# A graph-layer loop on one core: each engine's steps in another order, with one more step of lag

**Profiler page.** How to read it: one execution, slowest core, us unless ns; L and a number is a source line. 1 busy time by engine, 2 the same in 40 slices (tenths; PEclk the granted TensorE clock), 3 DMA queues, 4 the chain that set the end, 5 groups by cost and what they waited for, 6 DMA issues and landing times. The chain is left out here.

```text
span 3875.1 us, 84863 instructions
## 1 busy us (share of the span) xinstructions
PE 2972.4 (77%) x32489; PEld 2620.6 (68%) x32489; DVE 2655.6 (69%) x5210; ACT 1043.3 (27%) x2421; POOL 2074.6 (54%) x1914
## 2 busy tenths in 40 slices
PE   4899177887877877787877877777877877759990
PEld 4899066666666766666666766666666766659990
DVE  7755376676676676676676677676676677659984
ACT  0000133333333333333333333333333333310000
POOL 8600577666666666666666666666666665000002
PEclk9999988888888887887887887887888888879995
DMA  6000333333333333333333333333333333145640
GB/s 270 16 0 0 97 85 98 82 91 88 84 85 92 86 87 89 83 93 85 84 89 88 86 90 86 85 93 82 86 93 82 86 93 77 42 173 225 248 190 12
DMA packets 147819, 368.18 MB, mean 95 GB/s; under 512 B 79024, under 2 KB 79024, under 8 KB 143984
## 3 DMA queue, kind: packets, MB, share of 16 engines
q1 hardware_dynamic: 75652, 197.17, 16.3%
q0 software_dynamic: 69504, 164.37, 16.2%
q10 hardware_dynamic: 2284, 1.33, 0.1%
HBM read 258.14 MB, written 104.59 MB: 94 GB/s over the span
## 5 line engine op out<-in xcount | busy, mean ns | idle before, releaser
L676 POOL DMA_INDIRECT slot<-table,gidx x1616 | 1617.1, 1001 | 515.5 <-issue 491.5
L774 PE MATMUL route<-parts,oh_r 128*128 128x148 bf16 x16160 | 1194.3, 239 | 6.4 <-DVE parts L1038 6.4
L774 PEld LDWEIGHTS route<-parts,oh_r 128*128 128x128 bf16 x16160 | 1168.3, 103 | 27.5 <-issue 19.4
L934 DVE TENSOR_SCALAR oh_r<-iota_r,spot 128x1280 bf16<-128x1280 f16 x1616 | 770.9, 550 | 57.4 <-PE route L774 55.5
L817 ACT ACTIVATE routed<-route 128x444 bf16<-128x444 f32 (+1 forms) x808 | 386.7, 479 | 1019.3 <-PE route L774 1015.0
L685 POOL DMA_INDIRECT perm<-routed,sidx x202 | 276.2, 1368 | 615.5 <-ACT routed L817 453.8
L714 PE MATMUL gate<-w,hid 97*128 97x96 f32 x1616 | 260.8, 313 | 256.5 <-DVE val L1019 256.5
L714 PEld LDWEIGHTS gate<-w,hid 97*128 97x128 f32 x1616 | 229.5, 219 | 267.5 <-issue 267.5
L1339 PE MATMUL acc<-rows,onehot 128*128 128x147 bf16 x4080 | 331.2, 245 | 37.1 <-DVE onehot L1323 37.0
L1339 PEld LDWEIGHTS acc<-rows,onehot 128*128 128x128 bf16 x4080 | 330.8, 175 | 37.5 <-issue 37.2
L745 PEld LDWEIGHTS rank<-oh_b,lowered 128*128 128x128 bf16 x101 | 10.6, 105 | 453.5 <-DVE oh_b L899 452.9
(11 more groups left out here) (217 smaller groups left out, 3528.9 us busy)
## 6 DMA issues: line engine op xcount, KB each, us to landing
rows<-perm SPq DMA_DIRECT2D x26, 2960.0 KB, 10.5
oh_t<-dst_row SPq DMA_DIRECT2D x101, 512.0 KB, 4.6
attr<-in_edge_attr SPq DMA_DIRECT2D x101, 320.0 KB, 3.7
slot<-table,gidx POOLq DMA_INDIRECT x1616
perm<-zeros SPq DMA_DIRECT2D x28, 740.0 KB, 15.8
perm<-routed,sidx POOLq DMA_INDIRECT x202
table<-tab SPq DMA_DIRECT2D x3, 676.0 KB, 4.7
gidx<-src_pid SPq DMA_DIRECT2D x101, 8.0 KB, 4.2
```

The source lines that it names most:

```text
L676: e.indirect_dma_start(out=slot[:, s, g, :], out_offset=None, in_=table0, in_offset=bass.IndirectOffsetOnAxis(ap=gidx[:, s, g:g + 1], axis ...
L774: mm = e.matmul(route[:, phase % 2, RC * (j - a):RC * (j - a + 1)], oh_r[:, GR * g + q, j, :], parts[:, s % 2, GR * g + q, :], start=(q == ...
L934: oh = e.tensor_scalar(oh_r[:, c], iota_r[:, :, :], spot[:, s % 2, c:c + 1], None, ALU.is_equal)
```

**Timings so far.**

| what | value |
|---|---|
| median of 3 runs | 3877.59 us |
| the profiled execution, its own time | 3876.93 us |
| its span | 3875.1 us, 84863 instructions |
| PE (TensorE matmul) busy | 2972.4 us, 77% |
| DVE (VectorE) busy | 2655.6 us, 69% |
| POOL (GpSimd) busy | 2074.6 us, 54% |
| ACT (ScalarE) busy | 1043.3 us, 27% |
| q1, q0 (DMA), share of 16 engines | 16.3%, 16.2% |

**Task.**

```python
# layer 0
norm = deg_inv_sqrt[row] * deg_inv_sqrt[col]
out  = segment_sum(x[row] * norm[:, None], col)
x    = layernorm(x + out)
# layer 1 (h is x; H = 48, R = 40, emb rows of 32)
gate  = silu(edge_attr @ W1.T + b1) @ W2.T + b2
gate += sum(emb[z[src]] * (emb[z[dst]] @ adaptW.T), -1, keepdims=True)
cw    = where(dist < 6, 0.5 * (cos(pi * dist / 6) + 1), 0)
msg   = gate * h[dst] * (cw * node_mult[dst])[:, None]
agg   = segment_sum(msg, src) / clip(segment_sum(node_mult[dst], src), 1e-8)[:, None]
x     = layernorm(x + layernorm(h + agg) * gamma + beta)
```

**Modification.** The engines' lists in `over_tiles` get another order, and most entries of the second part one more step of lag: those of TensorE 4 in place of 3 and 5 in place of 4, those of VectorE 5 in place of 3, and `normalize` 2 in place of 1; `ranks` keeps 3 and goes behind the second half of the routing. So that parts can stand apart in a list, `edges` is cut into `index` and `weigh`, `window` into three, `buckets` loses `places`, `messages` becomes `keys`, `product`, `less_high` and `less_middle`, `route_onehots` and the wait of `routes` on `split_ok` go by halves, and `put_routed` takes a range of phases. The operations of a tile, their shapes and the buffers are the same.

```diff
--- before.py
+++ after.py
@@ -637,15 +637,16 @@
             with nc.Block() as block:
                 @block.sync
                 def _(e):
-                    def edges(i, s):
-                        t = U * i + s
-                        cols = bass.ds(t * G, G)
+                    def index(i, s):
                         if since(i, s, U):
                             e.wait_ge(gathered[s], 16 * G * i)
-                        e.dma_start(gidx[:, s, :], src_pid[:, cols]).then_inc(index_in[s], 16)
+                        e.dma_start(gidx[:, s, :], src_pid[:, bass.ds((U * i + s) * G, G)]).then_inc(index_in[s], 16)
+
+                    def weigh(i, s):
+                        t = U * i + s
                         if since(i, s, U):
                             e.wait_ge(val_ok, 2 * (t - U + 1))
-                        e.dma_start(weight[:, s, :], weights[:, cols]).then_inc(weight_in[s], 16)
+                        e.dma_start(weight[:, s, :], weights[:, bass.ds(t * G, G)]).then_inc(weight_in[s], 16)
 
                     def load(i, s):
...
                     with when(e, 1):
-                        over_tiles(e, NT, U, (edges, 0), (load, 3), (rows, 3))
+                        over_tiles(e, NT, U, (index, 0), (load, 4), (rows, 4), (weigh, 4))
...
                     with when(e, 1):
-                        over_tiles(e, NT, U, (gather, 0), (scatter, 5))
+                        over_tiles(e, NT, U, (gather, 0), (scatter, 6))
...
                     def routes(g):
                         def step(i, s):
                             t = U * i + s
-                            if g == 0:
-                                e.wait_ge(split_ok, 3 * (t + 1))
+                            e.wait_ge(split_ok, 3 * t + g + 2)
                             e.wait_ge(ohr, NG * t + g + 1)
                             for phase, (a, b) in enumerate(PHASES):
...
                     with when(e, 1):
                         e.wait_ge(ones_ok, 1)
-                        over_tiles(e, NT, U, (layer1(0), 3), (ranks, 3), (routes(0), 4), (layer1(1), 3),
-                                   (rows_of_groups, 3), (routes(1), 4), (pick(0), 3), (layer2(0), 3), (pick(1), 3),
-                                   (layer2(1), 3), (total, 0))
+                        over_tiles(e, NT, U, (layer1(0), 4), (pick(0), 4), (layer2(0), 4), (pick(1), 4),
+                                   (layer1(1), 4), (routes(0), 5), (layer2(1), 4), (rows_of_groups, 4),
+                                   (routes(1), 5), (ranks, 3), (total, 0))
...
-                    def put_routed(g):
+                    def put_routed(g, first, last):
                         def step(i, s):
                             t = U * i + s
                             if g == 0 and since(i, s, 2):
                                 e.wait_ge(scattered[s % 2], 16 * NG * pair_of(i, s))
-                            for phase, (a, b) in enumerate(PHASES):
+                            for phase in range(first, last):
+                                a, b = PHASES[phase]
                                 e.wait_ge(routing, NPH * (NG * t + g) + phase + 1)
...
-                    def window(i, s):
+                    def window_high(i, s):
                         if s % 2 == 0 and not is_last(i, s):
                             return
...
                                      of_pair[:, 1:3, 0:EM], ACT.Copy).then_inc(win_h, 1)
                         e.activation(win[:, even, 0:C], hm[:, :], ACT.Copy).then_inc(win_h, 1)
+
+                    def window_middle(i, s):
+                        if s % 2 == 0 and not is_last(i, s):
+                            return
+                        k = pair_of(i, s)
+                        even = s // 2 * 2
                         e.wait_ge(win_r, k + 1)
                         e.activation(win[:, even, AT[1]:AT[1] + C], hm[:, :], ACT.Copy).then_inc(win_m, 1)
+
+                    def window_halves(i, s):
+                        if s % 2 == 0 and not is_last(i, s):
+                            return
+                        k = pair_of(i, s)
+                        even = s // 2 * 2
                         e.wait_ge(win_h, 4 * (k + 1))
                         e.wait_ge(win_m, k + 1)
...
                     with when(e, 1):
-                        over_tiles(e, NT, U, (take_sums, 1), (silu(0), 3), (put_routed(0), 4), (silu(1), 3),
-                                   (window, 1), (put_routed(1), 4), (put_got(0), 3), (put_high(0), 3),
-                                   (put_got(1), 3), (put_high(1), 3), (put_middle(0), 3), (put_middle(1), 3))
+                        over_tiles(e, NT, U, (take_sums, 1), (silu(0), 4), (put_got(0), 4), (put_got(1), 4), (silu(1), 4),
+                                   (put_routed(0, 0, NPH), 5), (window_high, 1), (put_high(0), 4),
+                                   (put_routed(1, 0, 2), 5), (window_middle, 1), (put_middle(0), 4),
+                                   (put_high(1), 4), (put_routed(1, 2, NPH), 5), (window_halves, 1),
...
                         e.tensor_tensor(oh_b[:, :, :], number[:, 0:NB, :], bc_mid(bkt16[:, bass.ds(t * G, G)], NB),
                                         ALU.is_equal).then_inc(ohb, 1)
+
+                    def places(i, s):
                         e.wait_ge(row_in[s % 2], 16 * (pair_of(i, s) + 1))
                         e.tensor_scalar(oh_t[:, s % 2], oh_t[:, s % 2], iota_p[:, 0:1], None, ALU.is_equal
...
 
-                    def route_onehots(i, s):
-                        t = U * i + s
-                        wait_apart(e, placed, t + 1, passed)
-                        for g in range(NG):
+                    def route_onehots(g):
+                        def step(i, s):
+                            t = U * i + s
+                            if g == 0:
+                                wait_apart(e, placed, t + 1, passed)
                             if since(i, s, 1):
-                                e.wait_ge(routing, NPH * (NG * (t - 1) + g + 1))
+                                wait_apart(e, routing, NPH * (NG * (t - 1) + g + 1), passed)
                             for q in range(GR):
                                 c = GR * g + q
                                 oh = e.tensor_scalar(oh_r[:, c], iota_r[:, :, :], spot[:, s % 2, c:c + 1], None,
                                                      ALU.is_equal)
                             oh.then_inc(ohr, 1)
+                        return step
 
...
 
-                    def messages(i, s):
+                    def keys(i, s):
                         t = U * i + s
-                        cols = bass.ds(t * G, G)
                         if since(i, s, 2):
                             wait_apart(e, routing, NPH * NG * (t - 1), passed)
-                        e.tensor_copy(parts[:, s % 2, :, RC - 1], key16[:, cols]).then_inc(split_ok, 1)
-
-                        def product(m):
+                        e.tensor_copy(parts[:, s % 2, :, RC - 1], key16[:, bass.ds(t * G, G)]).then_inc(split_ok, 1)
+
+                    def product(m):
+                        def step(i, s):
+                            t = U * i + s
                             n = 2 * t + m
                             e.wait_ge(got_ok, n + 1)
                             e.tensor_tensor(prod[:, :, :], slot[:, s, m * HC:(m + 1) * HC, 0:EM],
...
                             e.tensor_tensor(val[:, m], val[:, m], bc_last(weight[:, s, m * HC:(m + 1) * HC], C),
                                             ALU.mult).then_inc(val_ok, 1)
-
-                        def less_high(m):
-                            n = 2 * t + m
+                        return step
+
+                    def less_high(m):
+                        def step(i, s):
+                            n = 2 * (U * i + s) + m
                             e.wait_ge(high, n + 1)
                             e.tensor_tensor(val[:, m], val[:, m], parts[:, s % 2, m * HC:(m + 1) * HC, 0:C],
                                             ALU.subtract).then_inc(rested, 1)
-
-                        def less_middle(m):
-                            n = 2 * t + m
+                        return step
+
+                    def less_middle(m):
+                        def step(i, s):
+                            n = 2 * (U * i + s) + m
                             e.wait_ge(mid, n + 1)
                             e.tensor_tensor(parts[:, s % 2, m * HC:(m + 1) * HC, 2 * MW:2 * MW + C], val[:, m],
                                             parts[:, s % 2, m * HC:(m + 1) * HC, MW:MW + C],
                                             ALU.subtract).then_inc(split_ok, 1)
-                        product(0)
-                        less_high(0)
-                        product(1)
-                        less_high(1)
-                        less_middle(0)
-                        less_middle(1)
+                        return step
 
                     with when(e, 1):
```

(17 more changed lines are left out.)

**Estimate beforehand.** PE and VectorE taking turns bound the loop; afterwards GpSimd at 23.2 us plus 1.3 makes 24.5 us a tile. Saving 4.1 x 101 = 414 us, less 25, gives 3489, taken as 3495 us, range 3410 to 3640.

**Effect.** Run time went down by 4.9%.

The changed kernel takes 3687.62 us (median of 8 runs, 3681.58 to 3693.28) against 3878.16 us for the kernel before on the same chip: a ratio of 0.9509 with a 95% interval of 0.9499 to 0.9520, 190 us less.

A forecast was written before the change was run, and what follows sets the result against it.

The forecast's parts named there:

- The turns between TensorE and VectorE: Edge-tile loop: PE and VectorE wait for each other, 5.5 us of PE's and 3.5 us of VectorE's time a tile.
- 22.5 us a tile for VectorE: Edge-tile loop, new order: VectorE's time with its short gaps, the other engine's input ready almost always.
- GpSimd then binds at 23.2 us: Edge-tile loop, new order: GpSimd's gathers, scatters and issue set the pace at 23.2 us a tile.
- what alternates, the loop's turn and contention: Edge-tile loop: allowance of about 1.3 us a tile on top of GpSimd's 23.2 us, giving 24.5 us.
- The 813 us: GpSimd's work in 1000 us of the loop before: gathers 548.0, scatters 97.4 and 167.3 of issue.
- The length of a tile before: Edge-tile loop before: 560 VectorE one-hots, 16 a tile, make 35 tiles in 1000 us, 28.6 us each.
- one more step to fill and drain: Ends of the edge-tile loop: the added step of lag gives back about 25 us of the 414 saved.
- ScalarE's one in-order list could hold the rows: Rival, edge-tile loop: late ScalarE pass holds rows and PE; 0.3 us more a tile, 3910 us; slower: chance 0.06.

**Why the prediction was wrong, and where it was right.**

**The outcome and its cause.** The change made the kernel faster by 190 us, 3878 to 3688, because TensorE and VectorE no longer take turns, so that GpSimd no longer waits for routed rows (177.5 us of 1000 before, none after); it gave no more because GpSimd's gathers got longer and GpSimd became the limit at 27.3 us a tile. Two numbers show the second half. With a wait between the routing one-hots on VectorE, which lets the gathers in and makes VectorE slower, the changed kernel took 3443 us; with a third buffer for the rows that are scattered, which takes away the wait that the profile shows as longest, it still took 3690 us.

**The turns between TensorE and VectorE: right.** The forecast was that the new order would take away VectorE's wait for the group rows (121.2 us of 1000), TensorE's for the bucket one-hots (107.0) and for the gate bank (85.6), and that VectorE and TensorE would then have each other's input nearly always. All three waits are gone from the top of the profile after. With the gathers let in, a tile took 24.7 us and the kernel 3443 us, 52 us under the 3495 us that were forecast, though VectorE had up to 2.2 us more work a tile. How far the new order would carry without GpSimd isn't shown: with the gathers let in GpSimd was still full (995 us of 1000), so the forecast of 22.5 us a tile for VectorE wasn't tested, and neither was the order without the longer lags.

**"GpSimd then binds at 23.2 us": the step that failed, by its size.** That GpSimd would bind was right. The forecast gave it 23.2 us of work a tile, its busy and issue time in the kernel before, where it waited 177.5 us of 1000 for routed rows, and 1.3 us for what alternates, the loop's turn and contention together: 24.5 us, and with it 3495 us for the kernel. Measured were 998 us of 1000 in 36.7 tiles, 27.2 us. Two things were too small.

The smaller is a count. The 813 us were divided by 35 tiles, though the 549 gathers in them are 34.3, and the issue of the two scatters was left out. One tile's operations in the kernel before, each with 0.305 us of issue, are 16 x (0.998 + 0.305) + 2 x (1.391 + 0.305) = 24.2 us, 1.0 us more than was forecast. With 24.2 + 1.3 = 25.5 us, and 28.99 us before, the same sum gives 3878 - 3.5 x 101 + 25 = 3550 us; the rest of the way to 3688 us is the larger term.

The larger is contention, for which the 1.3 us were to be enough. After the change the mean gather took 1243 ns for 998, 16 x 0.245 = 3.9 us a tile more, with 0.8 us less for the two scatters (995 for 1391 ns): 24.2 + 3.9 - 0.8 = 27.3 us. More than half of the 3.9 us are the gathers of 5.7 us, one in two tiles: (5.7 - 0.94) / 2 = 2.4 us. Nearly all the rest are gathers beside the other runs of routing one-hots: what they take above 0.94 us makes 1.4 us a tile, where it was 0.06. In the kernel before, the longest run of one-hots without a pause (16, 7.6 us) fell where GpSimd stood idle for rows; the new order puts the one-hots of `dst`, those of the buckets and eight of the routing's together just where GpSimd has gathers to issue. With one wait in the middle of each eight the 5.7 us became 3.85 us and the kernel took 3558 us, so the cost follows the length of the unbroken run.

The Trainium skill, page "SBUF — State Buffer", sections "SBUF: two separate sides" and "Who interferes with whom", says that VectorE in a two-port mode, which `tensor_scalar` can enter, and GpSimd exclude each other at a shared pair of SBUF ports, and that a DMA issued by GpSimd then waits for its descriptors. The gather of 5.70 us agrees in that it was held while VectorE made one-hots; no row shows the ports or the descriptors. The page has the pair held "for the whole instruction". Here a gather that began beside the one-hots of `dst` was held through ten instructions, eight of them about 0.47 us apart, until VectorE paused, and in other runs of the same eight a gather was let in after 1.1 us; the measurement decides.

**Scatter and its buffers: missed, and without weight.** I didn't follow that `put_rows`, the step of VectorE that writes the scatter's row numbers, waits for the scatter of two tiles back, 209.1 us of 1000 after. With three buffers TensorE waited 211.0 us for the gathers instead, and the time stayed. A wait at the top of the list named a symptom.

**The length of a tile before: slightly off.** I read 28.6 us from 1000 us. Over 2000 us it is 28.99 us. The forecast also gave back 25 us for one more step to fill and drain; this didn't show, since the 190 us saved are 15 more than 101 tiles of 1.73 us.

**"ScalarE's one in-order list could hold the rows": not seen.** GpSimd never waited for ScalarE's rows longer than an issue, 0.3 us.

**What to carry to other kernels.**

An engine's work a tile, read from a trace in which it idles, isn't a constant: when a new order fills its idle time, look at what its instructions will then run beside, above all at indirect DMAs of GpSimd beside long unbroken runs of 16-bit one-hots on VectorE. A few waits inside such a run (14 a tile cost VectorE 2.2 us) can be worth more than they cost where GpSimd is the limit, and were pure loss where it wasn't: 244 us gained in the changed kernel, 220 us lost in the kernel before. Count such work by one tile's operations, each with its issue: a sum over a stretch, divided by another engine's tiles, was 1.0 us short here. And when the top wait is for something that a full in-order list delivers, more buffers move the wait and don't shorten it.

**What the runs showed of the hardware.**

- A gather or scatter on GpSimd can be held to the end of a run of VectorE's instructions, across instructions: 5.70 us for one that takes 0.94 us alone, ending 0.83 us behind the run; 3.85 us, ending 0.83 us behind the fourth routing one-hot, with a wait there; 2.97 us, ending 0.86 us behind the first, with a wait there.
- Not every run holds: in the kernel before, two gathers inside a run of eight one-hots took 1.11 and 1.10 us, and the run 3.98 in place of 3.77 us. In the changed kernel nearly all that are held for over 3 us (48 of 49) began during `oh_d` (the one-hots of `dst`), the first instruction of the run of ten; a gather that began inside the routing one-hots took 1.26 us in the mean. In the kernel before, where another instruction and no routing one-hot follows `oh_d`, all 97 that began during it took 1.2 to 1.5 us. What decides who gets in was not tried and stays open.
- A wait of VectorE on its own last instruction costs (4.87 - 3.77) / 7 = 0.16 us with these one-hots, and (4.68 - 3.79) / 7 = 0.13 us where no gather or scatter ran beside them (the kernel before with the waits).
- The granted TensorE clock in the loop was higher the shorter a tile took: 0.78 at 30.95 us, 0.82 at 28.99, 0.87 at 27.26, 0.89 at 25.9 and 0.91 at 24.7 (each a mean of the two levels, 1.2 and 2.4 GHz). Which follows from which no run shows. It doesn't go by TensorE's idle time alone: with three buffers TensorE was idle 229 us of 1000 at a clock of 0.86, and in the kernel before 210 us at 0.82. PE's busy time is 95 us shorter in the changed kernel, off the path, since GpSimd set the pace.
